# Expert rows in whole blocks, with half blocks as two row tiles and one shared weighted block

### What does this kernel compute?

```python
B, S, H, E, I = (4, 256, 128, 8, 336)      # as run
gate = x @ gate_w[e].T                     # 336 rows of expert e
up = x @ up_w[e].T
y[e] = (silu(gate) * up) @ down_w[e].T     # 128 columns
out = sum(score[:, e:e + 1] * y[e] for e in range(8))
```

### What was edited?

- The hidden rows are put in a new order on the host. Per expert, rows 0 to 255 are two whole blocks, rows 256 to 319 are half a block, and the last 16 rows of all eight experts make one block of 128 (block 10, `SHARED`). Two experts (a pair) then have 5 blocks: one with a half for each, and 2 + 2 whole ones; with the shared one there are 21 blocks as before. The down weights have 21 blocks instead of 28 pieces.
- `down` of a pair multiplies the 64-row halves as two row tiles into two banks (2 and 3, in all batches), and then each expert's two whole blocks; `down` of the shared block is one matmul per 128 tokens.
- The shared block mixes experts, so its scores are put on before `down`: `spread` (ScalarE) repeats each score 16 times, `share` (TensorE) transposes that, `lift` (VectorE) multiplies it into `av`. `gather` adds this ninth part without a score.
- The ring `av` has 9 buffers instead of 6, some semaphores are merged, and all five orders of steps are written anew, in the mixture and in all stages woven with it.

```diff
+SHARED = 10
+REST = 16
+def rows_of(n):
+    if n == SHARED:
+        return [e * I + I - REST + h for e in range(E8) for h in range(REST)]
+    pair, k = divmod(n - (n > SHARED), 5)
+    if k == 0:
+        return [(2 * pair + a) * I + 2 * P + h for a in range(2) for h in range(P // 2)]
+    return [(2 * pair + (k - 1) // 2) * I + (k - 1) % 2 * P + h for h in range(P)]
+PARTS, RING = 9, 9
...
-        def DOWN_BANK(b, e):
-            return 2 + e % 2 if b == 3 else 2
+        def DOWN_BANK(k):
+            e = expert_of(k)
+            return 2 if e is None else 2 + e % 2
...
+            def spread(b, _):
+                act.wait_ge(sem("score_ready"), b + 1)
+                if b >= 1:
+                    act.wait_ge(sem("share_psum"), b)
+                act.activation(wide[:, :].rearrange("p (s r) -> p s r", r=REST), score[:, b % 2, :].unsqueeze(2).broadcast_to([P, 2 * E8, REST]),
+                               ACT.Copy).then_inc(sem("wide_ready"), 1)
...
+            def lift(b, _):
+                m = b * NB + SHARED
+                v.wait_ge(sem("av_ready"), m + 1)
+                v.wait_ge(sem("share_psum"), b + 1)
+                v.tensor_tensor(av[m % RING], av[m % RING], ps[:, 2, 256:512], ALU.mult).then_inc(sem("lifted"), 1)
...
+                if e is None:
+                    i = v.tensor_tensor(macc[:, :, :], y, macc[:, :, :], ALU.add)
...
-            def down(b, e):
-                m = b * E8 + e
-                pe.wait_ge(sem("av_ready"), b * NB + last(e) + 1)
-                bank = DOWN_BANK(b, e)
-                claim(bank, "y3_used", m + 1)
+            def share(b, _):
+                pe.wait_ge(sem("wide_ready"), b + 1)
+                claim(2, "lifted", b + 1)
                 for t in range(2):
-                    for n in range(first(e), last(e) + 1):
-                        i = mm(ps[:, bank, t * D:t * D + D], av[:, (b * NB + n) % 6, t * P:t * P + P],
-                               ld["dn"][:, PIECE.index((e, n)), :], n == first(e), n == last(e))
-                i.then_inc(sem("y3_psum"), 1)
+                    i = pe.transpose(ps[:, 2, 256 + t * P:256 + t * P + P], wide[:, t * P:t * P + P], ident[:, :])
+                i.then_inc(sem("share_psum"), 1)
+            def down(b, k):
+                if k == 2:
+                    pe.wait_ge(sem("lifted"), b + 1)
+                    claim(2, "y3_used", b * PARTS + 5)
+                    for t in range(2):
+                        i = mm(ps[:, 2, t * D:t * D + D], av[(b * NB + SHARED) % RING][:, t * P:t * P + P], ld["dn"][:, SHARED, :])
+                    i.then_inc(sem("y3_psum"), 1)
+                    return
+                pair = k - (k > 2)
+                m, n = b * PARTS + 2 * pair + (pair > 1), start_of(pair)
+                pe.wait_ge(sem("av_ready"), b * NB + n + 3)
+                claim(2, "y3_used", m + 1)
+                claim(3, "y3_used", m + 2)
+                for t in range(2):
+                    for a in range(2):
+                        row = slice(64 * a, 64 * a + 64)
+                        mm(ps[:, 2 + a, t * D:t * D + D], av[(b * NB + n) % RING][row, t * P:t * P + P],
+                           ld["dn"][row, n, :], True, False)
+                    for a in range(2):
+                        if a and t == 0:
+                            pe.wait_ge(sem("av_ready"), b * NB + n + 5)
+                        for u in (n + 1 + 2 * a, n + 2 + 2 * a):
+                            i = mm(ps[:, 2 + a, t * D:t * D + D], av[(b * NB + u) % RING][:, t * P:t * P + P],
+                                   ld["dn"][:, u, :], False, u == n + 2 + 2 * a)
+                        if t:
+                            i.then_inc(sem("y3_psum"), 1)
```

More of the change, by code:

```diff
@@ L28, with start_of, expert_of, final_part @@
 NB = E8 * I // P
[L31 to L46, removed]
+SHARED = 10
+REST = 16
+def start_of(pair):
+    return 5 * pair + (pair > 1)
+def rows_of(n):
[6 more added lines that the diff above has]
+PARTS, RING = 9, 9
+def expert_of(k):
+    return None if k == 4 else k - (k > 4)
+def final_part(n):
+    if n == SHARED:
+        return 4
+    pair, k = divmod(n - (n > SHARED), 5)
+    return 2 * pair + (pair > 1) + (k > 2)
 AH, MK = 50, 6
@@ L67 @@
[L67 to L81, removed]
@@ L82 @@
-gate3.13 down3.2 gate3.14 down3.3 gate3.15 gate3.16 down3.4 down3.5 gate3.17 gate3.18 gate3.19 gate3.20 down3.6
-down3.7
+like0.4 pick0.0 pick0.1 onehots0.0 block0.11 like0.5 block0.12 like0.6 token0.0 token0.1 token0.2 token0.3 token0.4
+token0.5 token0.6 token0.7 block0.13 mix0.0 pick1.0 pick1.1 onehots1.0 block0.14 like0.7 turn_20.0 query0.0 block0.15
+turn_q0.0 token1.0 by_query0.0 token1.1 by_query0.1 token1.2 by_query0.2 by_query0.3 token1.3 neg_max0.0 token1.4
+score0.0 token1.5 score0.1 value0.0 token1.6 score0.2 token1.7 value0.1 score0.3 mix1.0 value0.2 value0.3 out_turn0.0
@@ new lines @@
+turn_21.0 attend0.0 query1.0 project0.0 turn_q1.0 pick2.0 by_query1.0 pick2.1 turn_30.0 onehots2.0 by_query1.1 gate0.0
+route10.0 gate0.1 by_query1.2 gate0.2 route20.0 by_query1.3 gate0.3 gate0.4 neg_max1.0 gate0.5 score1.0 gate0.6
+gate0.7 down0.0 score1.1 gate0.8 value1.0 token2.0 gate0.9 token2.1 score1.2 token2.2 value1.1 gate0.10 token2.3
+gate0.11 share0.0 gate0.12 token2.4 score1.3 down0.1 value1.2 token2.5 down0.2 gate0.13 token2.6 gate0.14 token2.7
+value1.3 out_turn1.0 gate0.15 attend1.0 mix2.0 project1.0 pick3.0 pick3.1 onehots3.0 gate0.16 gate0.17 gate0.18
@@ new lines @@
+down0.3 gate0.19 gate0.20 turn_31.0 turn_22.0 route11.0 query2.0 gate1.0 route21.0 turn_q2.0 token3.0 by_query2.0
+gate1.1 down0.4 by_query2.1 gate1.2 token3.1 gate1.3 by_query2.2 gate1.4 token3.2 gate1.5 gate1.6 by_query2.3 token3.3
+gate1.7 gate1.8 neg_max2.0 gate1.9 down1.0 gate1.10 gate1.11 score2.0 token3.4 gate1.12 token3.5 share1.0 score2.1
+token3.6 value2.0 token3.7 gate1.13 gate1.14 mix3.0 score2.2 down1.1 score2.3 value2.1 turn_23.0 down1.2 query3.0
+value2.2 gate1.15 value2.3 turn_q3.0 out_turn2.0 gate1.16 attend2.0 gate1.17 project2.0 by_query3.0 down1.3
@@ new lines @@
+by_query3.1 gate1.18 gate1.19 turn_32.0 by_query3.2 gate1.20 gate2.0 gate2.1 by_query3.3 route12.0 gate2.2 gate2.3
+neg_max3.0 route22.0 score3.0 down1.4 score3.1 value3.0 gate2.4 gate2.5 score3.2 down2.0 gate2.6 gate2.7 score3.3
+value3.1 gate2.8 value3.2 gate2.9 gate2.10 share2.0 gate2.11 down2.1 value3.3 gate2.12 out_turn3.0 gate2.13 down2.2
+gate2.14 attend3.0 gate2.15 project3.0 gate2.16 gate2.17 down2.3 gate2.18 gate2.19 turn_33.0 gate2.20 down2.4 gate3.0
+route13.0 gate3.1 route23.0 gate3.2 gate3.3 gate3.4 gate3.5 gate3.6 gate3.7 gate3.8 down3.0 gate3.9 gate3.10 share3.0
@@ L84 @@
+gate3.11 gate3.12 down3.1 gate3.13 down3.2 gate3.14 gate3.15 gate3.16 gate3.17 down3.3 gate3.18 gate3.19 gate3.20
+down3.4
 """,
     "act": """
[L86 to L89, removed]
@@ L100 @@
-silu2.15 silu2.16 silu2.17 norms3_b3.0 silu2.18 turn_33.0 silu2.19 silu2.20 route13.0 silu3.0 silu3.1 silu3.2 silu3.3
-route23.0 silu3.4 silu3.5 silu3.6 silu3.7 silu3.8 silu3.9 silu3.10 silu3.11 silu3.12 silu3.13 silu3.14 silu3.15
-silu3.16 silu3.17 silu3.18 silu3.19 silu3.20
+soft0.0 soft0.1 block0.9 onehots0.0 block0.10 like0.4 block0.11 block0.12 soft1.0 like0.5 soft1.1 block0.13 like0.6
+onehots1.0 norms1_b0.0 block0.14 like0.7 turn_20.0 block0.15 turn_q0.0 half1.0 half1.1 half1.2 half1.3 soft2.0
@@ new lines @@
+neg_max0.0 half1.4 prob0.0 prob0.1 half1.5 prob0.2 prob0.3 keep0.0 half1.6 prob0.4 prob0.5 half1.7 prob0.6 keep0.1
+prob0.7 keep0.2 keep0.3 norms1_b1.0 soft2.1 turn_21.0 attend0.0 turn_q1.0 norms3_b0.0 onehots2.0 turn_30.0 silu0.0
+route10.0 silu0.1 silu0.2 route20.0 silu0.3 silu0.4 neg_max1.0 silu0.5 prob1.0 prob1.1 silu0.6 spread0.0 silu0.7
+prob1.2 half2.0 prob1.3 keep1.0 half2.1 silu0.8 half2.2 silu0.9 keep1.1 silu0.10 soft3.0 half2.3 prob1.4 prob1.5
+half2.4 prob1.6 prob1.7 silu0.11 keep1.2 silu0.12 half2.5 half2.6 silu0.13 half2.7 keep1.3 attend1.0 soft3.1 silu0.14
@@ new lines @@
+silu0.15 onehots3.0 silu0.16 silu0.17 norms1_b2.0 silu0.18 norms3_b1.0 silu0.19 turn_31.0 turn_22.0 route11.0 silu0.20
+turn_q2.0 half3.0 silu1.0 route21.0 silu1.1 silu1.2 half3.1 silu1.3 silu1.4 silu1.5 half3.2 silu1.6 half3.3 silu1.7
+silu1.8 silu1.9 neg_max2.0 silu1.10 prob2.0 half3.4 prob2.1 spread1.0 half3.5 silu1.11 half3.6 silu1.12 half3.7
+silu1.13 prob2.2 prob2.3 keep2.0 prob2.4 prob2.5 norms1_b3.0 keep2.1 turn_23.0 prob2.6 prob2.7 keep2.2 silu1.14
+keep2.3 silu1.15 turn_q3.0 attend2.0 silu1.16 norms3_b2.0 silu1.17 silu1.18 turn_32.0 silu1.19 silu1.20 silu2.0
@@ new lines @@
+silu2.1 route12.0 silu2.2 silu2.3 neg_max3.0 prob3.0 prob3.1 route22.0 prob3.2 prob3.3 keep3.0 silu2.4 silu2.5 prob3.4
+prob3.5 silu2.6 silu2.7 spread2.0 keep3.1 silu2.8 keep3.2 silu2.9 silu2.10 prob3.6 prob3.7 silu2.11 keep3.3 silu2.12
+silu2.13 silu2.14 attend3.0 silu2.15 silu2.16 silu2.17 norms3_b3.0 silu2.18 silu2.19 turn_33.0 silu2.20 route13.0
```

(109 more changed lines are left out.)

52 lines of the change are left out of this document (11 added, 41 removed).

### What does the profiler show before the change?

One profiled execution on the slowest core, in us unless ns is written; L12 is line 12 of the kernel. 1 busy time (PEld: TensorE's weight loads), 2 busy tenths in 40 slices (PEclk: granted clock), 3 DMA queues, 4 the chain that ended last, 5 costly groups with the idle time before them and its releaser, 6 DMA issues.

```text
span 393.8 us, 8554 instructions
## 1 busy us (share of the span) xinstructions
PE 362.4 (92%) x3080; PEld 293.9 (75%) x3080; DVE 296.2 (75%) x1223; ACT 203.7 (52%) x411; POOL 102.5 (26%) x243
## 2 busy tenths in 40 slices
PE   8988889999965679699999999999999999999996
PEld 6967665578944467477787988787787876787995
DVE  6899789899998798789998879997227652345643
ACT  3563447720521047257786256668763679736421
POOL 5810203001630015426142783221326100020000
PEclk9999999985596669999999999999999999999999
DMA  7990000000032000000000000000000000000000
GB/s 239 334 347 2 2 2 3 0 2 2 0 103 86 2 0 4 0 2 2 1 2 2 2 0 2 2 13 2 2 2 0 2 17 0 2 2 13 2 0 14
DMA packets 6007, 11.95 MB, mean 30 GB/s; under 512 B 1869, under 2 KB 4429, under 8 KB 5454
## 3 DMA queue, kind: packets, MB, share of 16 engines
q1 hardware_dynamic: 5966, 11.41, 8.3%
HBM read 10.89 MB, written 0.52 MB: 29 GB/s over the span
## 4 chain that ended last, share of the span: by engine, by line
PE 73%; DVE 18%; ACT 5%; issue 4%; POOL 0%; DVEq 0%; POOLq 0%
PE ps L1266 69%; DVE mx L1172 2%; PE ps L1548 2%; DVE tix L1002 1%; DVE Y L1098 1%; DVE Xb L1108 1%; DVE top L995 1%; ACT probs L724 1%; ACT L625 1%; PE ps L1607 1%; ACT Sb L529 1%; DVE Xb L1085 1%; DVE xnb L1232 1%; DVE Gb L952 1%; DVE Sb L831 0%
## 5 line engine op out<-in xcount | busy, mean ns | idle before, releaser
L1266 PE MATMUL ps<-dnb,Sb 128*128 128x128 f32 x448 | 55.8, 277 | 0.2
L1266 PEld LDWEIGHTS ps<-dnb,Sb 128*128 128x128 f32 x448 | 53.6, 192 | 3.2 <-issue 1.1
L1266 PEld LDWEIGHTS ps<-Y,Xb 128*128 128x128 f16 x640 | 44.5, 166 | 9.8 <-issue 6.5
L625 ACT ACT_TABLE_LOAD x38 | 48.8, 1283 | 0.7
L1266 PE MATMUL ps<-Y,Xb 128*128 128x32 f16 (+1 forms) x640 | 46.9, 239 | 1.8 <-DVE Xb L1108 1.2
L767 ACT ACTIVATE Sb<-ps 128x256 f32<-128x256 f32 x84 | 31.1, 381 | 32.4 <-PE ps L1266 32.1
L529 ACT ACTIVATE Sb<-ps 128x256 f32<-128x256 f32 (+2 forms) x54 | 26.3, 493 | 37.4 <-PE ps L1266 20.4
L1266 PE MATMUL ps<-ctxTb,sb_guT 128*128 128x256 f32 x168 | 43.1, 388 | 0.7 <-DVE Sb L1242 0.6
L1232 DVE SCALAR_TENSOR_TENSOR xnb<-ps,score,xnb 128x128 f32<-128x128 f32 x56 | 17.0, 346 | 35.4 <-PE ps L1266 35.4
L1266 PE MATMUL ps<-Xb,sb_guT 128*128 128x256 f32 x168 | 41.6, 386 | 0.4 <-DVE Sb L1242 0.4
L1108 DVE TENSOR_TENSOR Xb<-elT,grid 128x2048 f16<-128x2048 f16 x32 | 39.4, 1239 | 1.6 <-PE ps L1266 1.2
(11 more groups left out here) (289 smaller groups left out, 660.1 us busy)
## 6 DMA issues: line engine op xcount, KB each, us to landing
sb_guT<-in_guT SPq DMA_DIRECT2D x1, 2688.0 KB
dnb<-in_dn SPq DMA_DIRECT2D x1, 1792.0 KB
simb<-in_w_q SPq DMA_DIRECT2D x1, 1024.0 KB, 6.5
simb<-in_w_qT SPq DMA_DIRECT2D x1, 1024.0 KB, 7.5
Gb<-in_dft SPq DMA_DIRECT2D x2, 256.0 KB, 3.2
Gb<-in_ctx SPq DMA_DIRECT2D x1, 512.0 KB, 3.6
sb_x<-in_x SPq DMA_DIRECT2D x1, 512.0 KB, 5.0
sb_downT<-in_downT SPq DMA_DIRECT2D x1, 512.0 KB, 9.6
```

Source lines behind the costliest of these rows:

```text
L625: act.activation(sm[:, 63:64], tg[:, 0:1], func).then_inc(sem("table_ready"), 1)
L1266: return pe.matmul(o, l, r, start=start, stop=stop)
```

### What were the times without the change?

| what | before |
|---|---|
| median of 3 runs, us | 401.76 (398.6 to 402.22) |
| the profiled execution's own time, us | 395.57 |
| its span, us | 393.8 |
| TensorE matmul busy, us (share) | 362.4 (92%) |
| VectorE busy, us (share) | 296.2 (75%) |
| ScalarE busy, us (share) | 203.7 (52%) |
| GpSimd busy, us (share) | 102.5 (26%) |
| share of the chain that ended last: TensorE, VectorE, ScalarE | 73%, 18%, 5% |
| mean granted TensorE clock, share of full speed | 0.948 |

### Faster or slower?

Change in run time: +0.9%.

The changed kernel took 400.98 us in the median of 10 runs (399.66 to 408.2), the kernel before 398.5 us beside it (395.62 to 403.48). The ratio is 1.009, 95% interval 1.0059 to 1.012: slower by 0.9%, about 3.6 us, where 8.4 us less were forecast. Some executions of every kernel run at a lower mean granted clock and take one to two per cent longer (here 405.69 and 408.2 us), and all ratios here compare the others alone. The profiled execution took 400.77 us, its span is 399.0 us against 393.8.

The account below looks back on a forecast made before the run. TensorE was taken as the limit where the mixture runs; 9 us of gain less 0.6 us of tail took 401.8 us down by 8.4 to 393.4 us, with a range of 388.5 to 398.7.

Parts of the forecast that it names:

- expected gain: Down matmuls on TensorE: 448 records become 344 to 360 whole-record equivalents, losing 88 to 104 of 125 ns, 11 to 13 us.
- two halves cost little more than one whole: Down matmuls on TensorE: row tiles overlap, so the 128 half records stand for 64 to 80 whole ones.
- what TensorE saves reaches the end, mostly: Whole kernel: of the 11 to 13 us that TensorE loses, 9 us were counted as gain.
- VectorE holds up the first two batches: Stretch from 187 us: VectorE, busy 42.83 of 49 us, gets more work; batches 0 and 1 give back under 3 us each.
- the new orders as neutral: Early stages: their new orders of steps were taken as neutral, with no time added or saved.
- the tail: End of the kernel: the last pair ends with two experts' gathers instead of one, 0.62 us more.
- The strongest way to the other side: 12 pairs of batches 0 to 2: bank 3 claims and gather waits, 17 us, about 407 us; slower by over 1%: 0.06.

### Why was the prediction wrong?

**Main cause.** The change was forecast to make the kernel 2.1% faster (401.8 to 393.4 us), and it became 0.9% slower (ratio 1.009), because the half blocks, multiplied as row tiles, cost TensorE as much as the whole records that had gone (448 became 272, and 128 half ones). Half records of 64 rows start in twos, here called a pass. In the changed kernel's trace a visit to row tiles (two passes between whole records) takes 0.62 us, 0.40 us more than the two whole records' time (0.112 us each) that it was to take. There are 32 visits, so by this 12.8 us are lost, against 11 to 13 us of expected gain. Two kernels show it from both sides: with each half multiplied as a whole block with zero weights, twice the array for the same numbers, the ratio fell from 1.009 to 0.998; with the two halves as a single whole block, as cheap as the forecast had them (part of the result left out), it fell to 0.994, and TensorE was busy 10.4 us less. That accounts for 6 us by the ratios, and 8.4 us by traces and spans at equal clock, of the 12 us between forecast and result.

**The step that failed** is "two halves cost little more than one whole": the 128 half records were to stand for 64 to 80 whole ones, and took 32 x 0.62 = 19.8 us, as long as 177, where 176 whole ones had gone. The price was taken from row tiles that the kernel before already had: 32-row records of 256 columns that ran 3.2 times as fast as whole ones. That they overlap is right and holds for the halves: with a pair's halves of both token blocks brought into one stretch of four passes, the third pass starts 0.11 us after the second, the time of one whole block. But that figure was of 16 records in a row with twice the columns, so the ways in and out were spread over a long visit. Here a visit is two passes of 128 columns between whole blocks. Its first pass, its second, and the first two whole records behind it each start 0.20 to 0.22 us after the one ahead, instead of 0.11. In the weight loads the loss stands in one place at each end: from whole blocks to row tiles, and back again, the next load starts 0.31 us behind the load ahead of it, instead of 0.11. The Trainium skill, TensorEngine Tiling (Array Packing), Key Properties, has the rule: a change of the tiling mode drains TensorE. The trace agrees, with about 0.2 us at each of the two changes of a visit.

**Partly right: what TensorE saves reaches the end, mostly.** Three quarters were reckoned. Among kernels with the new orders this holds: in the stretch from the first mixture on, 10.4 us less TensorE work (halves as one block) made it 8.4 us shorter, and 3.7 us less (padded halves) made it 2.9 us shorter. Against the kernel before it doesn't: with the halves as one block TensorE is busy 9.5 us less there, where 104 records at 125 ns would be 13, and the stretch is only 4.4 us shorter. That VectorE holds up the first two batches, as the forecast gave for the loss, was not tested.

**Wrong, smaller: the new orders as neutral.** The same stretch of the changed kernel has TensorE idle 10.2 us instead of 7.0, and the largest growth is in waits for the attention's row maxima (0.4 us before, 2.3 us after); the transposes ahead of the first mixture come 1.15 us later. So the result is slower and not only equal, and even cheap halves gave 0.6% and not 2.1%. These waits came with the orders: with the old blocks in the new orders they take 2.3 us too, and that kernel's ratio was 1.0175 (7 us, with 2.3 us more in which the old downs wait for their blocks). With the new layout in the old orders the ratio was 1.054, and with only the first steps in the old order 1.016. Each mixture is worse than either kernel, which is what one expects when a list of steps fits the blocks that it was made for, but this is not shown by itself. How much of the other idle time the new layout forces remains open.

**Right: the tail.** Two gathers more behind the last matmul, 0.62 us, as reckoned.

**The strongest way to the other side did not come.** It was that pairs wait for both banks, up to 17 us: waits for gathers went from 0.8 to 0.7 us. The kernel got slower on another way.

### What carries over to other kernels?

A speed-up of row tiles read from a long run of them can't be carried over to a short visit: count the changes between whole blocks and row tiles, price each visit from the starts of the records around one (here 0.4 us beyond its passes), and use row tiles only where many passes follow each other. For a few half blocks among whole ones, padding with zero rows was cheaper (0.998 against 1.009). An order of steps is tuned to one set of blocks; when the work changes, its waits must be priced too, and a new order isn't neutral. And busy times of groups whose records overlap are not to be added up: the two groups of down matmuls after the change have 37.8 and 19.5 us, but all of them together 52.4.

### What did the runs show of the hardware?

- At a change from 128-row blocks to 64-row tiles, and back, the next weight load starts 0.31 us behind the load ahead of it, where loads in a row, of either kind, start 0.11 us apart. It was so at all 32 ways out and at the 16 ways in behind a whole down record.
- By the starts of the matmuls, row tiles of 64 rows and 128 columns reach the rate of one whole block per pass (0.11 us) only from the third pass of a visit; the first two passes and the first two whole records behind take 0.20 to 0.22 us each.
- Busy time and the mean duration of a record show little of this: a record lasts 272 to 377 ns in both kernels, since records overlap. Only the distances of their starts show it.
